# GRU over 1024 sequences: the copy of the transposed input made once per half of 512 columns instead of once per lane of 256

## The edit

ScalarE's two copies of a half, each of one lane's 256 columns of xT, become one copy of all 512 columns. The first copy, which stood ahead of the tanh of lane 0's second step, goes; the one behind that tanh becomes the wide one. The same is done for the two halves loaded before the loop. The semaphore s_parts now counts one per half, and TensorE's waits on it count with it.

```diff
             def x_wait(j, k, ended_landed):
-                pe.wait_ge(s_parts, LANES * k + LANES)
+                pe.wait_ge(s_parts, k + 1)
                 pe.wait_ge(s_end[j], ended_landed)
...
             pe.wait_ge(s_h[0], n * QUAD_STEPS + 1)
-            pe.wait_ge(s_parts, LANES * (2 * n + 2))
+            pe.wait_ge(s_parts, 2 * n + 2)
...
-            def operand(j, lane, k):
+            def operands(j, k):
 
                 act.wait_ge(s_xT, k + 1)
-                nc.scalar.copy(x_parts[j][:, pair(lane)], xT[j][:, pair(lane)]).then_inc(s_parts, 1)
+                nc.scalar.copy(x_parts[j][:, :], xT[j][:, :]).then_inc(s_parts, 1)
...
             for k in range(2):
-                for lane in range(LANES):
-                    operand(k, lane, k)
+                operands(k, k)
...
                     update(1, 0, s + 1)
-                    operand(j, 0, k + 2)
                     candidate(j, 1, 0, s + 1)
-                    operand(j, 1, k + 2)
+                    operands(j, k + 2)
                     reset(j, 1, 1, s + 1)
                     update(1, 1, s + 1)
```

## What the kernel has to compute

```python
B, T, D, H, N_MID = (1024, 256, 64, 128, 125000)   # as written; this case has 512 rows (4 groups of 128)

mask = jnp.arange(t)[None, :] < seq_lens[:, None]

def step(h, inp):
    xt, m = inp
    xh = jnp.concatenate([xt, h], axis=-1)
    g = jax.nn.sigmoid(xh @ gate_kernel + gate_bias)
    r, u = jnp.split(g, 2, axis=-1)
    xrh = jnp.concatenate([xt, r * h], axis=-1)
    c = jnp.tanh(xrh @ cand_kernel + cand_bias)
    h_new = u * h + (1.0 - u) * c
    h = jnp.where(m[:, None], h_new, h)
    return (h, None)

x = embedding[item_his]
hT, _ = lax.scan(step, jnp.zeros((b, 128)), jnp.swapaxes(x, 0, 1))
```

## Baseline

| | before |
|---|---|
| median of 3 runs | 819.76 us (819.76 to 820.99) |
| the profiled execution | 820.52 us, span 818.7 us |
| granted TensorE clock, mean | 0.982 |
| TensorE busy | 747.4 us, 91% of the span |
| VectorE busy | 643.3 us, 79% |
| GpSimd busy | 562.0 us, 69% |
| ScalarE busy | 516.8 us, 63% |
| x_parts copies on ScalarE | 264 of 128x256, 97.4 us, 370 ns each |

### Profiler output for the unedited kernel

The page is one execution under the profiler, slowest core; times in us unless marked ns, Lnnn a source line. Parts: engine busy times, 40 slices in busy tenths (PEclk is TensorE's granted clock), DMA queues, the critical chain, the costliest instruction groups (busy, mean ns, idle before and its releaser), DMA issues.

```text
span 818.7 us, 21532 instructions
## 1 busy us (share of the span) xinstructions
PE 747.4 (91%) x6026; PEld 689.8 (84%) x6026; DVE 643.3 (79%) x2390; ACT 516.8 (63%) x1967; POOL 562.0 (69%) x707
## 2 busy tenths in 40 slices
PE   1249999999999999999999999999999999999992
PEld 0149989998888999889898999899999998999992
DVE  6737878887777888778787888888888887888882
ACT  1116767766666767666666667676766766667661
POOL 6646767776766777667676777677777776777772
PEclk9969999999999999999999999999999999999997
DMA  2653684554585655736858443443357443443332
GB/s 84 79 21 30 36 36 36 35 32 32 37 29 34 37 37 35 29 35 35 35 31 35 36 36 37 27 37 36 36 31 34 37 37 36 29 37 36 37 36 18
DMA packets 31250, 29.54 MB, mean 36 GB/s; under 512 B 11466, under 2 KB 22348, under 8 KB 31244
## 3 DMA queue, kind: packets, MB, share of 16 engines
q0 software_dynamic: 17472, 18.39, 46.6%
q1 hardware_dynamic: 13772, 11.10, 5.1%
HBM read 28.06 MB, written 1.38 MB: 36 GB/s over the span
## 4 chain that ended last, share of the span: by engine, by line
POOL 34%; issue 29%; DMA 22%; PE 7%; POOLq 1%; DVE 1%; ACT 1%; DVEq 0%; ACTq 0%
POOL x_raw L359 31%; DMA x_raw<-in_L_rec_embedding_dram,item_now 22%; POOL item_now L355 3%; PE RC L466 3%; PE U L466 1%; POOLq L392 1%; PE RC L447 1%; PE RC L443 1%; PE RC L445 1%; DVE x_split L729 1%; PE xT L436 1%; POOL out_dram L406 0%; ACT r_gate L546 0%; DVE rh L773 0%; PE U L447 0%
## 5 line engine op out<-in xcount | busy, mean ns | idle before, releaser
L359 POOL DMA_INDIRECT x_raw<-in_L_rec_embedding_dram,item_now x536 | 517.2, 965 | 223.0 <-issue 185.6
L466 PE MATMUL RC<-rh,w_h 128*128 128x128 f32 x1040 | 214.6, 288 | 20.1 <-DVE rh L773 20.1
L773 DVE TENSOR_TENSOR rh<-r_gate,h 128x128 f32<-128x128 f32 x520 | 154.7, 297 | 97.6 <-ACT r_gate L546 89.5
L546 ACT ACTIVATE r_gate<-RC 128x128 f32<-128x128 f32 x521 | 144.3, 277 | 127.0 <-PE RC L466 111.1
L466 PE MATMUL RC<-h,w_h 128*128 128x128 f32 x1042 | 217.8, 291 | 0.3 <-DVE h L802 0.2
L466 PE MATMUL U<-h,w_h 128*128 128x128 f32 x1040 | 206.7, 281 | 0.0
L554 ACT ACTIVATE cand<-RC 128x128 f32<-128x128 f32 x520 | 144.1, 277 | 86.6 <-PE RC L466 86.0
L443 PE MATMUL RC<-x_parts,w_x_hi 128*128 128x256 f32 x523 | 191.4, 366 | 1.3 <-DMA bias_rows<-ended_dram 1.3
L466 PEld LDWEIGHTS RC<-rh,w_h 128*128 128x128 f32 x1040 | 159.0, 193 | 26.1 <-DVE rh L773 23.1
L797 DVE SCALAR_TENSOR_TENSOR fresh<-u_gate,cand 128x128 f32<-128x128 f32 x521 | 152.4, 293 | 34.3 <-ACT cand L554 27.0
L466 PEld LDWEIGHTS RC<-h,w_h 128*128 128x128 f32 x1042 | 159.4, 193 | 7.9 <-DVE h L802 0.9
(11 more groups left out here) (112 smaller groups left out, 612.5 us busy)
## 6 DMA issues: line engine op xcount, KB each, us to landing
x_raw<-in_L_rec_embedding_dram,item_now POOLq DMA_INDIRECT x536
turn_now<-turn_dram SPq DMA_DIRECT2D x66, 128.0 KB
bias_rows<-ended_dram SPq DMA_DIRECT2D x132, 1.0 KB
ranked<-sorted_dram SPq DMA_DIRECT2D x1, 516.0 KB, 3.7
records<-in_r_item_his_dram SPq DMA_DIRECT2D x1, 512.0 KB, 5.5
ended_dram<-ended SPq DMA_DIRECT2D x5, 64.0 KB, 3.5
len_row_i<-in_r_seq_lens_dram SPq DMA_DIRECT2D x1, 256.0 KB, 3.4
turn_dram<-turns SPq DMA_DIRECT2D x2, 128.0 KB, 3.8
```

The costliest lines, as they stand in the source:

```text
L359: pool.indirect_dma_start(x_raw[j][:, c, :], None, embedding[:, :], bass.IndirectOffsetOnAxis(item_now[j][:, c:c + 1], 0)).then_inc(s_x[j] ...
L466: return nc.tensor.matmul(out_cols, w_h[:, w], operand, start=False, stop=True, skip_group_check=True)
L546: nc.scalar.activation(r_gate[lane][:, :], RC[lane][j][:, r_col(step)], ACT.Sigmoid).then_inc(s_r[lane], 1)
L773: nc.vector.tensor_tensor(rh[lane][:, :], r_gate[lane][:, :], h[lane][:, :], ALU.mult).then_inc(s_rh[lane], 1)
```

## Measured

The edit hardly moved the run time (+0.49%).

The kernel became slower by half a per cent: 824.29 us (median of 5 runs, 823.70 to 826.53) against 820.79 us for the kernel before (median of 5, 819.76 to 822.36). That is 3.5 us by the medians; the ratio is 1.0049, with a 95% interval of 1.0029 to 1.0069, which is 4.0 us. The profiled execution took 824.06 us, with a span of 822.3 us and a mean granted clock of 0.994. The clock does not explain the loss: that mean was 0.982 in the kernel before, and 1.00 in both from 100 to 380, 400 to 590 and 610 to 780 us.

A forecast was written before the change was run, and what follows sets the result against it. The prediction took TensorE as close to saturated in the loop, with a short wait for lane 1's rh in each half. It summed 820 plus 9 minus 4 to 825.0 us, range 819.5 to 832.0 us.

The forecast's parts named there:

- The removed first copy gives nothing: ScalarE, ahead of the tanh: leaving out this copy saves no time, as the tanh already waited 0.21 us for TensorE.
- The second copy was to grow: ScalarE, just before lane 1's r_gate: the copy made wide goes from 0.37 us to about 0.57 us.
- The r_gate was to move: ScalarE, behind the wide copy: r_gate starts 0.20 us later if the copy released it, 0.05 to 0.10 if its product; 0.07 taken.
- TensorE has no later slack in the half: VectorE passes r_gate's delay through rh to TensorE, which cannot make it up; times 130 halves, about 9 us.
- The 4 us taken off: Gathered rows, for which ScalarE waited 16.5 us in 18 halves: with a slower TensorE fewer come late, giving back 4 us.
- the input products that read the wide copy do not wait: TensorE's input products: the wide copy still ends about two microseconds before them, so no time is added.
- The way to the other side: Rival: late gathers, not TensorE, pace most halves; ScalarE, with 0.1 us less work each, splits rows sooner: 818 us; faster 0.08.

## Review

### Why the prediction was right, and what in it was the wrong size

The forecast was 825.0 us, slower, in a range of 819.5 to 832.0 us; 824.29 us was measured. ScalarE's two copies of a half of the loop, 256 columns each, had become one copy of 512 columns at the place of the second. The main cause of the slowdown is that this wide copy, 581 ns instead of 370 ns, holds back the sigmoid r_gate of lane 1 that ScalarE runs next. That sigmoid feeds r times h on VectorE and then a product that TensorE has to wait for. r_gate starts 0.465 us behind the start of the copy instead of 0.41 us, and an undisturbed half of the loop takes 5.62 instead of 5.55 us (every second half, the even ones; most of the odd ones 5.71 instead of 5.65 us). When the same wide copy stood two activations later, the kernel took 821.47 us, as long as the kernel before (821.35 us).

Point by point:

- "The removed first copy gives nothing" was right. With the first copy left out and the second kept narrow the time was 821.37 us, ratio 1.0005 to the kernel before. The tanh behind it waited for TensorE that much longer.
- The second copy was to grow to about 0.57 us, and it took 0.581 us. The estimate came from the one copy of that width that the kernel had already.
- The r_gate was to move by 0.05 to 0.10 us, with 0.07 us taken, and it moved by 0.055 us. The question was which of two things released r_gate before, its product or the copy. It was the product. The narrow copy ended 0.04 or 0.05 us before r_gate started, and since the changed kernel shows ScalarE starting a sigmoid 0.12 us before a copy ends, the narrow copy had left some 0.16 us of slack. Of the 0.21 us that the copy grew, that much was free. The prediction left open which of the two it was, and the kernel before could have told: in all 130 halves its second copy starts 0.10 or 0.11 us before the end of the tanh in front of it (408.50 against 408.33 plus 0.28), so r_gate, too, could have started before the end of the copy. The Trainium skill, in "ScalarE: Activation LUTs", section "What ACT_TABLE_LOAD costs", says that activations one behind the other overlap by about 93 ns; the trace agrees in kind, with 0.12 us between the copy and the sigmoid here. By the page's figure the delay would have been, as an estimate, 0.07 us (0.57 less 0.09, against 0.41).
- That TensorE has no later slack in the half, so that 0.07 us times 130 halves is about 9 us, was too much; this is the term with the wrong size. With gathers that are never late the same change costs 6.4 us (801.77 to 808.18 us). What fails is that the delay holds in every half. In the trace of the changed kernel with a quarter of the gathers left out, so that none comes late, 64 even halves are 0.07 us longer and 46 odd ones 0.06 us, 7.2 us together. In 17 odd halves between about 400 and 600 us the delay is worth nothing: they last 5.74 us with either copy, which takes 1.2 us off the 9. Another 1.2 us is a difference in the first half of the loop alone, which the runs do not explain. In those 17 halves VectorE runs an extra predicated copy between lane 0's r times h and lane 1's blend. The r_gate of lane 0 that leads up to it starts 1.33 or 1.34 us behind the start of ScalarE's copy in both kernels, so VectorE comes to lane 1's blend at the same time in both, and lane 1's new state h comes out at the same time.

Distances from the start of the copy in front show that, for two such halves. First the kernel before, where that copy starts at 460.37:

```profile
461.70 0.28 ACT L546 ACTIVATE r_gate<-RC 128x128 f32<-128x128 f32 x1 [0.42 <-PE RC L466]
...
462.26 0.30 DVE L792 COPY_PREDICATED kept<-turn_now,zeros 128x128 f32<-128x128 int32 x1
...
462.79 0.29 DVE L802 TENSOR_TENSOR h<-kept,fresh 128x128 f32<-128x128 f32 x1
...
463.00 0.10 PEld L447 LDWEIGHTS U<-bias_rows,bias_w 128*128 128x128 bf16 x1
...
463.13 0.30 PEld L466 LDWEIGHTS RC<-h,w_h 128*128 128x128 f32 x2
463.13 0.49 PE L466 MATMUL RC<-h,w_h 128*128 128x128 f32 x2
...
463.46 0.39 PE L466 MATMUL U<-h,w_h 128*128 128x128 f32 x2
```

And the kernel after, where it starts at 462.61:

```profile
463.95 0.28 ACT L546 ACTIVATE r_gate<-RC 128x128 f32<-128x128 f32 x1 [0.41 <-PE RC L466]
...
464.50 0.30 DVE L790 COPY_PREDICATED kept<-turn_now,zeros 128x128 f32<-128x128 int32 x1
...
465.03 0.29 DVE L800 TENSOR_TENSOR h<-kept,fresh 128x128 f32<-128x128 f32 x1
...
465.32 0.10 PEld L447 LDWEIGHTS U<-bias_rows,bias_w 128*128 128x128 bf16 x1
...
465.38 0.30 PEld L466 LDWEIGHTS RC<-h,w_h 128*128 128x128 f32 x2
...
465.45 0.42 PE L466 MATMUL RC<-h,w_h 128*128 128x128 f32 x2
...
465.70 0.39 PE L466 MATMUL U<-h,w_h 128*128 128x128 f32 x2
```

The predicated copy stands 1.89 us behind the start of the copy in both, the new state h 2.42 us in both (2.41 or 2.42 us in 31 of the 34 such halves of the two traces). Without a predicated copy there, as in the halves at 408.50 us before and 398.41 us after, h starts 2.24 us behind the copy in the kernel before and 2.30 us in the one after: there the delay goes through. TensorE is late in the new kernel up to the weight load ahead of the product with h (2.71 against 2.63 us). The weight load (PEld) of that product itself starts 0.05 and 0.06 us after the end of h, at 2.76 and 2.77 us, and the product after it stands at 3.09 us in both. So in these halves TensorE waits for h with either copy, and the 0.08 us by which it was late shorten that wait. This is read from the traces; no run took the predicated copy away.

- The 4 us taken off because fewer gathers come late had the right sign and was too much. With late gathers the loss is 3.5 us by the medians (4.0 us by the ratio of 1.0049), without them 6.4 us (7.0 us): two to three us come back. In the two traces the 21 halves that are late in either got 1.8 us shorter. The two errors, 9 for 6.4 and 4 for two to three, cancelled for the most part, which is luck.
- That the input products that read the wide copy do not wait was right: the first of them starts 2.5 us behind its end (401.52 us for the copy at 398.41 plus 0.58 us).
- The way to the other side, that late gathers set the pace of most halves, does not hold. With a quarter of the gathers taken away the kernel took 801.77 us, some 20 us less, but the halves that had not been late stayed at 5.55 and 5.65 us. Of the 18.2 us between the two traces 14.2 lie in the 17 late halves, 0.8 in all other halves, and the rest ahead of and behind the loop's copies. That way also put ScalarE's saved work at some 0.1 us in each half; two copies of 0.37 us against one of 0.57 us are 0.17 us, and 0.16 us was measured.

What stays open is how exactly these two to three us come back. The halves that are late in either of two equally fast kernels differ by 2.0 us in sum between their traces (the kernel before and the one without the first copy), and the two losses are each known to about 0.2 or 0.3% only.

### What to carry to other kernels

Merging two small instructions of an engine into one large one saves the fixed part of one, here 0.16 us in a half. In this kernel that was worth nothing, since the saved time fell where the engine was waiting. It is paid for with a longer time in which the engine can take nothing else, so look first at which instruction is next in that engine's order, what releases it, and who waits for it. Put two activations later, where the engine stands idle long enough, the same wide copy cost nothing. When a kernel is a repeated pattern, compare the shortest and the usual length of one repeat before and after; a change of 0.07 us in 5.55 us is plain there, while sums of idle time by engine hide it.

### What the hardware showed that was not expected

- ScalarE's copy out of PSUM took 370 ns for 256 columns and 581 ns for 512, so 0.82 ns a column and some 160 ns fixed, and a sigmoid could start 0.12 us before such a copy ended (0.46 or 0.47 us after its start in 129 of 130 halves). So rows of one engine in a profile overlap, and an instruction that starts right at the end of the one before may have been waiting for something else.
- The mean length of the sigmoids rose with the wide copy in front (u_gate from 277 to 282 ns, r_gate from 277 to 282 ns), since the two just behind it, which start before the end of the instruction in front of them, show as 0.29 and 0.30 us long.
